# Graph layer: layer-2 sums one step later, four buffers, edge loads issued by ScalarE

### Which function is being tuned?

```python
e = leaky_relu(a_src[src] + a_dst[dst], 0.2)          # 8 heads, with self-loops
alpha = softmax over the edges of one target (e)
msg = h[src] * alpha[:, :, None]                      # 8 heads x 64 channels
out = segment_sum(msg, dst, num_segments=N) + bias
# in the same pass, the linear attention over all rows:
q = softmax(xn @ Wq.T + bq); k = softmax(xn @ Wk.T + bk)   # over the 64 channels of a head
context = k^T v;  out = (q @ context) * D_inv + q
```

### Which lines change?

The buffers of the edge rows, messages, masks, copied sums and scatter indices go from two to four; the self message keeps two. The loads of the edge rows move from SyncE, which issued them in batches at four-step borders, to ScalarE, which issues one in each step, three steps ahead of its use. TensorE's sum, ScalarE's copy and GpSimd's scatter of a tile each come one step later than before. The waits follow the number of buffers.

```diff
-        edge_y = place("edge_y", [ROWS, 2, 2, D])
-        m2 = place("m2", [ROWS, 2, D])
+        edge_y = place("edge_y", [ROWS, 4, 2, D])
+        m2 = place("m2", [ROWS, 4, D])
         m2s = place("m2s", [ROWS, 2, D])
...
-            def load_edges(t):
-                j = t % 2
-                if t < 2:
-                    sp.wait_ge(al_out[1], 1)
-                    sp.wait_ge(g2_stash[0], 16 * (ET // 2))
-                    sp.wait_ge(g2_stash[1], 16 * (ET // 2))
-                else:
-                    sp.wait_ge(m2_set, t - 1)
-                sp.dma_start(edge_y[:, j, :, :].rearrange("p r d -> p (r d)"),
-                             edge_y_table[t * ROWS:(t + 1) * ROWS, :]).then_inc(edge_y_load[j], 16)
...
-                    if isinstance(i, int) and i >= LOGIT_PAIRS:
-                        for t in range(ET):
-                            if (SUM_AT - 1 + t - (t < 2)) // SUBS == m:
-                                load_edges(t)
...
             def scatter_z(t):
-                j = t % 2
+                j = t % 4
                 pool.wait_ge(z_out, t + 1)
-                if t >= 2:
-                    pool.wait_ge(z_store[j], 16 * (t // 2))
+                if t >= 4:
+                    pool.wait_ge(z_store[j], 16 * (t // 4))
...
-                        if 0 <= t - 2 < ET:
-                            scatter_z(t - 2)
+                        if 0 <= t - 3 < ET:
+                            scatter_z(t - 3)
...
+            def load_edges(t):
+                j = t % 4
+                if t < 4:
+                    for stash in g2_stash:
+                        act.wait_ge(stash, 16 * (ET // 2))
+                else:
+                    act.wait_ge(m2_set, t - 3)
+                act.dma_start(edge_y[:, j, :, :].rearrange("p r d -> p (r d)"),
+                              edge_y_table[t * ROWS:(t + 1) * ROWS, :]).then_inc(edge_y_load[j], 16)
+
             def rows_of_z(t):
-                j = t % 2
+                j = t % 4
                 act.wait_ge(z_bank, t + 1)
-                if t >= 2:
-                    act.wait_ge(z_store[j], 16 * (t // 2))
+                if t >= 4:
+                    act.wait_ge(z_store[j], 16 * (t // 4))
...
-                    if late and 0 <= g - SUM_AT - 2 < ET:
-                        rows_of_z(g - SUM_AT - 2)
+                    if late and 0 <= g - SUM_AT - 3 < ET:
+                        rows_of_z(g - SUM_AT - 3)
                     exponentials(i, u)
+                    if late and 0 <= g - SUM_AT + 3 < ET:
+                        load_edges(g - SUM_AT + 3)
...
-                dve.wait_ge(edge_y_load[j], 16 * (t // 2 + 1))
-                if t >= 2:
-                    dve.wait_ge(z_bank, t - 1)
+                dve.wait_ge(edge_y_load[t % 4], 16 * (t // 4 + 1))
+                if t >= 4:
+                    dve.wait_ge(z_bank, t - 3)
...
-                    if late and 0 <= g - SUM_AT - 1 < ET:
-                        sum_by_target(g - SUM_AT - 1)
+                    if late and 0 <= g - SUM_AT - 2 < ET:
+                        sum_by_target(g - SUM_AT - 2)
```

More of the change, by code:

```diff
@@ L299, in gps_layer @@
         cursor[0] = EDGES
-        edge_y = place("edge_y", [ROWS, 2, 2, D])
-        m2 = place("m2", [ROWS, 2, D])
+        edge_y = place("edge_y", [ROWS, 4, 2, D])
+        m2 = place("m2", [ROWS, 4, D])
         m2s = place("m2s", [ROWS, 2, D])
[L303 to L306, removed]
+        same2 = place("same2", [ROWS, 4, ROWS])
+        goes2 = place("goes2", [ROWS, 4, ROWS])
+        z32 = place("z32", [ROWS, 4, D])
+        scat2 = place("scat2", [ROWS, 4], I32)
         assert cursor[0] <= QUERIES
@@ L459, in gps_layer @@
         g2_load = [sem(f"g2_load{j}") for j in range(2)]
-        z_store = [sem(f"z_store{j}") for j in range(2)]
+        z_store = [sem(f"z_store{j}") for j in range(4)]
         tok_store = [sem(f"tok_store{j}") for j in range(2)]
@@ L540, in gps_layer @@
         lt_out = sem("lt_out")
-        edge_y_load = [sem(f"edge_y_load{j}") for j in range(2)]
+        edge_y_load = [sem(f"edge_y_load{j}") for j in range(4)]
         m2s_set = sem("m2s_set")
@@ L657, in gps_layer @@
         SOFT_AT, SUM_AT = LOGIT_PAIRS * STEPS, LOGIT_PAIRS * STEPS + 17
-        assert SUM_AT + ET + 2 <= PAIRS * STEPS
+        assert SUM_AT + ET + 3 <= PAIRS * STEPS
         SORT_AT, GATHER_AT = 1, SUBS + 3
@@ L1081, in own_message @@
             def own_message(t):
-                j = t % 2
-                pool.wait_ge(edge_y_load[j], 16 * (t // 2 + 1))
+                j, k = t % 2, t % 4
+                pool.wait_ge(edge_y_load[k], 16 * (t // 4 + 1))
                 if t >= 2:
                     pool.wait_ge(m2_set, t - 1)
-                nc.gpsimd.tensor_tensor(groups(m2s[:, j, :], HEADS), groups(edge_y[:, j, 1, :], HEADS),
+                nc.gpsimd.tensor_tensor(groups(m2s[:, j, :], HEADS), groups(edge_y[:, k, 1, :], HEADS),
                                         spread(alpha_s[:, t, :], HD), ALU.mult).then_inc(m2s_set, 1)
             def scatter_z(t):
-                j = t % 2
+                j = t % 4
                 pool.wait_ge(z_out, t + 1)
-                if t >= 2:
-                    pool.wait_ge(z_store[j], 16 * (t // 2))
+                if t >= 4:
+                    pool.wait_ge(z_store[j], 16 * (t // 4))
                 nc.gpsimd.tensor_copy(scat2[:, j:j + 1], scat_i[:, t:t + 1]).then_inc(z_staged, 1)
@@ L1135, in _ @@
                 serve_pair(i)
-            for j in range(2):
-                pool.wait_ge(z_store[j], 16 * (ET // 2))
+            for j in range(4):
+                pool.wait_ge(z_store[j], 16 * (ET // 4))
             phase_end(pool, 3)
@@ L1797, in message2 @@
                     dve.wait_ge(al_out[1], 1)
-                dve.wait_ge(edge_y_load[j], 16 * (t // 2 + 1))
-                if t >= 2:
-                    dve.wait_ge(z_bank, t - 1)
-                nc.vector.tensor_tensor(groups(m2[:, j, :], HEADS), groups(edge_y[:, j, 0, :], HEADS),
+                dve.wait_ge(edge_y_load[t % 4], 16 * (t // 4 + 1))
+                if t >= 4:
+                    dve.wait_ge(z_bank, t - 3)
+                nc.vector.tensor_tensor(groups(m2[:, t % 4, :], HEADS), groups(edge_y[:, t % 4, 0, :], HEADS),
                                         spread(alpha_e[:, t, :], CLS), ALU.mult).then_inc(m2_times, 1)
                 tgt = dst_bc[0:ROWS, t * ROWS + 1:(t + 1) * ROWS + 1]
-                nc.vector.tensor_scalar(same2[:, j, :], tgt, dst_f[:, t:t + 1], None, ALU.is_equal)
-                nc.vector.tensor_scalar(goes2[:, j, :], tgt, dst_bc[0:ROWS, t * ROWS:t * ROWS + 1], last_row[:, :],
+                nc.vector.tensor_scalar(same2[:, t % 4, :], tgt, dst_f[:, t:t + 1], None, ALU.is_equal)
+                nc.vector.tensor_scalar(goes2[:, t % 4, :], tgt, dst_bc[0:ROWS, t * ROWS:t * ROWS + 1], last_row[:, :],
                                         ALU.is_equal, ALU.mult).then_inc(mask2_set, 1)
@@ L1811, in add_own @@
                 dve.wait_ge(m2s_set, t + 1)
-                nc.vector.tensor_tensor(m2[:, j, :], m2[:, j, :], m2s[:, j, :], ALU.add).then_inc(m2_set, 1)
+                nc.vector.tensor_tensor(m2[:, t % 4, :], m2[:, t % 4, :], m2s[:, j, :], ALU.add).then_inc(m2_set, 1)
             def keys_queries(i, u):
@@ L2243, in sum_by_target @@
                     pe.wait_ge(z_out, t)
-                    nc.tensor.matmul(z, goes2[:, j, :], z32[:, 1 - j, :], start=True, stop=False)
-                nc.tensor.matmul(z, same2[:, j, :], m2[:, j, :], start=t == 0, stop=True).then_inc(z_bank, 1)
+                    nc.tensor.matmul(z, goes2[:, t % 4, :], z32[:, (t - 1) % 4, :], start=True, stop=False)
+                nc.tensor.matmul(z, same2[:, t % 4, :], m2[:, t % 4, :], start=t == 0, stop=True).then_inc(z_bank, 1)
             def serve_pair(i):
```

### What did one profiled run look like?

One profiled execution on the slowest core, in us unless ns is written; L12 is line 12 of the kernel. 1 busy time (PEld: TensorE's weight loads), 2 busy tenths in 40 slices (PEclk: granted clock), 3 DMA queues, 4 the chain that ended last, 5 costly groups with the idle time before them and its releaser, 6 DMA issues.

```text
span 3320.4 us, 48937 instructions
## 1 busy us (share of the span) xinstructions
PE 3062.2 (92%) x15371; PEld 2481.5 (75%) x15371; DVE 1930.6 (58%) x3810; ACT 1247.8 (38%) x2949; POOL 1795.9 (54%) x1624
## 2 busy tenths in 40 slices
PE   5999999999998999959999998777799999969998
PEld 4777888888886888837777775455688888858886
DVE  6645243443445333317777875545589998946665
ACT  3333333433431111115555553333244444434443
POOL 3556333333332444427887874445467777755554
PEclk8999999999998999979999998888699999979999
DMA  5544554555543121155666444442558876545553
GB/s 160 142 99 128 159 187 166 204 166 185 188 141 113 68 82 61 37 125 162 216 215 207 156 131 141 141 125 67 165 144 187 180 183 177 172 128 191 178 185 107
DMA packets 200347, 495.48 MB, mean 149 GB/s; under 512 B 57262, under 2 KB 57358, under 8 KB 189964
## 3 DMA queue, kind: packets, MB, share of 16 engines
q1 hardware_dynamic: 107732, 329.97, 32.5%
q10 hardware_dynamic: 46408, 94.41, 9.8%
q0 software_dynamic: 46080, 69.67, 7.4%
HBM read 275.23 MB, written 230.40 MB: 152 GB/s over the span
## 4 chain that ended last, share of the span: by engine, by line
PE 61%; issue 12%; POOL 11%; DVE 8%; DMA 6%; ACT 1%; POOLq 0%; DVEq 0%; SPq 0%; ACTq 0%
PE bank L440 18%; PE bank L442 18%; PE bank L441 18%; DMA xn<-in_x 2%; POOL y_in L1177 2%; DMA att_bc<-in_L_gnn_att_dst 1%; PE bank L2404 1%; POOL token_of_slot L1186 1%; POOL h1l L959 1%; POOL attn L1147 1%; PE bank L2098 1%; PE bank L2396 1%; POOL kbuf L1103 1%; POOL kl L1112 1%; POOL k_total L1107 1%
## 5 line engine op out<-in xcount | busy, mean ns | idle before, releaser
L959 POOL TENSOR_TENSOR h1l<-relu,h1h 128x500 fp32r<-128x500 f32 x160 | 271.6, 1706 | 327.3 <-ACT h1h L1277 313.6
L440 PE MATMUL bank<-W2h,h1h 128*125 128x512 f32 x640 | 260.0, 406 | 10.6 <-POOL h1l L959 10.6
L1390 ACT ACTIVATE kbuf<-kbuf,kq_max 125x64 f32<-125x64 f32 x640 | 161.6, 335 | 283.8 <-DVE kq_max L1826 283.8
L440 PE MATMUL bank<-xTh,W1h 128*128 128x500 f32 x640 | 252.4, 394 | 7.8 <-ACT h1h L1277 6.4
L441 PE MATMUL bank<-W2l,h1h 128*125 128x512 f32 x640 | 255.2, 399 | 0.0
L442 PE MATMUL bank<-W2h,h1l 128*125 128x512 f32 x640 | 254.9, 398 | 0.0
L442 PE MATMUL bank<-xTh,W1l 128*128 128x500 f32 x640 | 252.3, 394 | 0.0
L441 PE MATMUL bank<-xTl,W1h 128*128 128x500 f32 x640 | 249.2, 389 | 0.0
L1103 POOL TENSOR_TENSOR kbuf<-kbuf,kq_rec 125x512 f32<-125x512 f32 x80 | 132.1, 1651 | 164.0 <-DVE kq_rec L1833 163.6
L1275 ACT ACTIVATE relu<-bank,b_col 128x500 f32<-128x500 f32 x160 | 108.6, 679 | 262.1 <-PE bank L442 223.9
L1558 DVE TENSOR_TENSOR xTl<-bank,xTh 128x500 fp32r<-128x500 f32 x80 | 50.8, 674 | 230.2 <-ACT xTh L1242 230.1
(11 more groups left out here) (377 smaller groups left out, 9314.1 us busy)
## 6 DMA issues: line engine op xcount, KB each, us to landing
xt_hi_table<-xTh SPq DMA_DIRECT2D x20, 1000.0 KB
xt_lo_table<-xTl SPq DMA_DIRECT2D x20, 1000.0 KB
y_table<-y2o ACTq DMA_DIRECT2D x80, 250.0 KB
kTh<-xt_hi_table SPq DMA_DIRECT2D x20, 1000.0 KB, 7.0
kTl<-xt_lo_table SPq DMA_DIRECT2D x20, 1000.0 KB, 10.7
q_table<-qbuf ACTq DMA_DIRECT2D x80, 250.0 KB
x_table<-x1row ACTq DMA_DIRECT2D x20, 903.0 KB
xn<-in_x SPq DMA_DIRECT2D x20, 896.0 KB
```

Of the source, the lines that this page charges most:

```text
L440: nc.tensor.matmul(out_, ah, bh, start=first and n == 0, stop=False)
L959: nc.gpsimd.tensor_tensor(h1l[:, f, :], relu[:, f % 2, :], h1h[:, f, :].bitcast(F32), ALU.subtract).then_inc(h_lo, 1)
L1390: ins = nc.scalar.activation(buf[:, k, h * HD:(h + 1) * HD], buf[:, k, h * HD:(h + 1) * HD], ACT.Exp, bias=kq_max[:, b, n, h:h + 1])
```

### How fast was the old version?

| | |
|---|---|
| median of 3 runs | 3323.59 us (3323.01 to 3328.15) |
| profiled execution | 3322.19 us |
| its span | 3320.4 us |
| PE busy | 3062.2 us (92%) |
| DVE busy | 1930.6 us (58%) |
| ACT busy | 1247.8 us (38%) |
| POOL busy | 1795.9 us (54%) |
| mean granted TensorE clock | 0.953 |
| granted clock from 1820 to 1900 us / from 2060 to 2140 us | 1.00 / 0.80 |
| PE busy in the same two stretches of 80 us | 80.00 us / 58.66 us |

### What was expected?

VectorE's chain was taken to set the pace, with late edge loads on the path: nineteen spacings falling from 289.9 to 232.8 us take off 57 us, giving 3266 us, 1.7% faster, range 3255 to 3284 us.

### Faster or slower?

New time over old: 0.9845, so faster.

The changed kernel took 3269.85 us in the median of four runs (3266.64 to 3271.29), the kernel before 3323.3 us on the same chip (3309.81 to 3328.15). The ratio is 0.9845, with a 95% interval of 0.9827 to 0.9863: faster by 1.5%, 53.5 us between the medians. The profiled executions have spans of 3268.6 and 3320.4 us, 51.8 us apart.

A forecast was written before the change was run, and what follows sets the result against it.

The forecast's parts named there:

- The pace of an undisturbed step: Layer-2 message sums, second pass: 12.25 us between VectorE's additions; nineteen spacings take 232.8 us instead of 289.9.
- its 57 us: Time leaving the twenty sum steps when nineteen spacings of 15.3 us each become 12.25 us each.
- VectorE's two masks: In sum steps without a stall they run beside GpSimd: 1.07 and 1.46 us, against 0.28 and 0.34 after one.
- The wait for GpSimd's self message: At the end of each sum step VectorE awaits it before adding; claimed to stay.
- moving the sum on TensorE one step later shortens nothing by itself: Sum steps: TensorE's work fits inside VectorE's 12.25 us and the self message is still awaited, so no gain.
- the wait for earlier scatters lies off the path: ScalarE's wait before copying a sum goes, but was claimed to lie off the path; no size given.
- the four loads of a batch as issued in a row: SyncE issues four edge loads in a row after the next rows' loads; five VectorE waits make 60.8 us.
- The lead: ScalarE issues each edge load about three steps, some 36 us, ahead of use; all five load waits should go.
- The rival: TensorE's gaps keep matmuls 0.43 us apart: 17.2 us a step, kernel about 3361 us; little weight, slower 0.03.

### Why was the prediction right, and where it was not?

The main cause of the faster kernel: before, SyncE issued the loads of the edge rows so late that VectorE waited for them at the start of five of the twenty sum steps, 60.8 us in all. Issued by ScalarE three steps ahead into four buffers, they are never waited for. With the loads alone changed, and all else as before, the stretch from VectorE's first multiply of edge rows to its last took 232.9 us, with the whole change 232.6 us, before 289.9 us. No run left the loads on SyncE but ahead of its row loads, so it is not shown that another queue was needed.

The forecast was 3266 us, and 3269.85 us were measured. Point by point:

- The pace of an undisturbed step, 12.25 us, was read from the kernel before and put into all nineteen spacings: 232.8 us forecast, 232.6 us measured. Reading the step that already ran without the stall was better than subtracting the waits.
- The prediction explained the 3.8 us between its 57 us and the 60.8 us of waits by VectorE's two masks, which take longer in a step without a stall. This does not add up: by its own figures the masks give back 1.91 us in each of five steps, some 9.5 us, and 9.5 us is what the trace shows. Subtracted from 60.8 us that leaves 51.3 us. The missing 5.3 us are the scatter waits told of below, which the prediction held to be free. The sum came out right because it went by whole steps and so contained both.
- The wait for GpSimd's self message was said to stay: 69.4 us before, 69.3 us after.
- That moving the sum on TensorE one step later shortens nothing by itself failed. With the sums alone changed (one step later, with four buffers, the loads still on SyncE) the stretch fell by 27.4 us, and the kernel took 0.9945 times as long (0.9925 to 0.9964). The step that was overlooked: SyncE issues a batch of edge loads only behind the next row loads, and those wait until TensorE has worked the keys of two steps back, which stand in TensorE's order behind the sum of the step before. Ahead of the last three of the five batches TensorE had stood idle 4.7 to 5.3 us before that sum, and ScalarE's copy of the sum before it, held up by a scatter, ended the wait. With the sum later that wait was gone; one batch was issued 7.0 us before VectorE's wait instead of 1.7 us after its start, and the five waits fell from 60.8 to 38.8 us. Whether the later place or the buffers did it was not parted. Beside early loads the later sum is worth nothing measurable: 232.6 against 232.9 us. The two halves overlap and do not add.
- That the wait for earlier scatters lies off the path failed as well. In three steps of the kernel before it held ScalarE up for 8.0 to 8.8 us and stretched the step to 13.6 to 14.4 us, 5.3 us in all; and the copies that it held up ended TensorE's waits told of above, so it had a part in the late loads too. With the loads alone early these waits, still with two buffers, were at most 6.3 us long and no step was stretched.
- The prediction took the four loads of a batch as issued in a row. The row of the profile, 31.90 us long, merges four issues: in the batch of 2107.38 the third came at 2126.74 and the fourth at 2139.02, each right after an addition of VectorE that freed one of the two buffers. Only the first load of a batch was waited for.
- The lead: "some 36 us ahead" was more than needed. With one step of lead the waits came back at 12.4 us in five steps, and the stretch took 237.9 us.
- The rival, TensorE held at its lower clock by its gaps, did not come: the mean granted clock in the stretch rose from 0.86 to 0.95.
- The stretch itself gave the 57 us forecast. The 3.9 us between forecast and result are of the size of what lies ahead of it: the profiled execution reached the stretch 5.1 us later, for a reason that no run shows, and the runs of the kernel before are spread wider than that (3309.81 to 3328.15 us).

### What carries over to other kernels?

When a stage shows stalls only in some of its steps, read the pace of a step without one and multiply; the stalls' sum overstates the gain when work that the stall had set apart runs side by side again. Ask what each load's issue waits for, engine by engine: a queue that works in order puts a small urgent load behind a large one that waits for another engine. Give such a load a queue whose order matches its use, and a lead above its landing time beside the other traffic (here 11 to 17 us from issue to use where it was waited for, against a step of 12.25 us).

### What did the runs show of the hardware?

The first load of a batch, 500 KB of edge rows, took 13.2 to 16.6 us from issue to its multiply on SyncE's queue, behind the row loads: five batches in the kernel before, five with the sums alone changed. On ScalarE's queue, with one step of lead, the longest took 14.9 us, with the row loads issued 2 us after it. The Trainium skill, "DMA: Bandwidth & Descriptors", section "Issuing engines are not separate DMA queues", says that DMAs of all issuing engines run on the same 16 DMA engines and interleave; the 14.9 us on the other queue agree with it.

The two masks of VectorE, 125x125 each, took 0.28 and 0.34 us right after a stall and 1.07 and 1.46 us in steps where GpSimd multiplied its key tile and added it at the same time (1.39 and 1.30 us long). The timeline of the kernel before, first a step with a stall, then the next one:

```profile
2121.21 0.28 DVE L1804 TENSOR_SCALAR same<-dst_bc,dst_f 125x125 f32<-125x125 f32 x1
2121.40 0.34 DVE L1805 TENSOR_SCALAR goes<-dst_bc,last_row 125x125 f32<-125x125 f32 x1
...
2122.65 1.04 POOL L1109 TENSOR_TENSOR qbuf<-qbuf,kq_rec 125x512 f32<-125x512 f32 x1 [14.46 <-DVE kq_rec L1833]
...
2131.13 1.39 POOL L1103 TENSOR_TENSOR kbuf<-kbuf,kq_rec 125x512 f32<-125x512 f32 x1 [2.85 <-DVE kq_rec L1833]
...
2131.53 1.07 DVE L1804 TENSOR_SCALAR same<-dst_bc,dst_f 125x125 f32<-125x125 f32 x1
...
2132.52 1.46 DVE L1805 TENSOR_SCALAR goes<-dst_bc,last_row 125x125 f32<-125x125 f32 x1
...
2132.59 1.30 POOL L1107 TENSOR_TENSOR k_total<-k_total,kbuf 125x512 f32<-125x512 f32 x1
```

In the step with the stall GpSimd had been idle for 14.46 us until 2122.65, so the masks ran alone. In the next one each mask ends close to the end of one GpSimd operation: the first at 2132.60 with GpSimd's multiply at 2132.52, the second at 2133.98 with its addition at 2133.89. The Trainium skill, "SBUF — State Buffer", section "Who interferes with whom", counts tensor_scalar among the operations that can take the port pair shared with GpSimd, where the loser waits for the other's whole instruction; these ends agree with that, though no run here took GpSimd's work away from a step without a stall to show it.
